# Edge loop of a graph network on one core: order around the turn of exponents, and who makes the factor matrix and one target comparison in four

## What was changed

In front of `to_rows`, TensorE now runs `encode` and `factors`; before, both came behind it. `diag` is made by ScalarE from the identity and the factor, without the subtraction of the identity, so that `node_scale` takes `1 - first` in place of 1 as its second operand; ScalarE makes that column too (`others`). Of every four pairs' target comparisons, ScalarE makes one, in two operations (a Square of the difference, then a Relu of one less it), three passes ahead.

```diff
+        by_scalar = lambda g: g >= SELECTED and g % 4 == 3
+        by_vector = lambda g: g + 1 - max(0, (g - 3) // 4)
...
             def first_edge(ch):
-                act.wait_ge(oht_made, 4 * ch + 1)
-                nc.scalar.copy(first[:, ch % 4:ch % 4 + 1], oht[:, 2 * ch % OT, 0:1]).then_inc(first_kept, 1)
+                act.wait_ge(oht_made, by_vector(4 * ch))
+                head_edge = oht[:, 2 * ch % OT, 0:1]
+                nc.scalar.copy(first[:, ch % 4:ch % 4 + 1], head_edge).then_inc(first_kept, 1)
+                nc.scalar.activation(others[:, ch % 4:ch % 4 + 1], head_edge, ACT.Identity, bias=c.ones[:, 0:1], scale=-1.0).then_inc(first_kept, 1)
+
+            def select(g):
+                half, y = divmod(g, 2)
+                act.wait_ge(rel_loaded[half % OT], (half // OT + 1) * 16)
+                part = oht[:, half % OT, 2 * y * UE:2 * (y + 1) * UE]
+                nc.scalar.activation(part, part, ACT.Square, bias=c.iota_p[:, :], scale=-1.0).then_inc(oht_squared, 1)
+                act.wait_ge(oht_squared, 2 * (g // 4) - 1)
+                nc.scalar.activation(part, part, ACT.Relu, bias=c.ones[:, 0:1], scale=-1.0).then_inc(oht_squared, 1)
...
             def factor(ch):
                 act.wait_ge(fall_made, ch + 1)
                 nc.scalar.activation(fall, fall, ACT.Exp).then_inc(factor_made, 1)
+                act.wait_ge(factor_made, ch + 1)
+                if ch:
+                    act.wait_ge(factored, ch)
+                nc.scalar.activation(diag, c.ident[0:H, 0:H], ACT.Identity, scale=fall).then_inc(diag_made, 1)
...
+                if t % CS == 3 and by_scalar((t + 3) // 2) and t + 3 < SLOTS:
+                    select((t + 3) // 2)
                 for ch in due(t, 7):
                     factor(ch)
...
                     aggregate(a)
-                for ch in due(t, 8):
-                    to_rows(ch)
-                    factors(ch)
                 for ch in due(t, 2):
                     to_edges(ch)
                 for ch in due(t, 6):
                     chain(ch)
                 if t % 2 == 0 and t // 2 + 1 < SLOTS // 2:
                     encode(t // 2 + 1)
+                for ch in due(t, 8):
+                    factors(ch)
+                    to_rows(ch)
...
-            def fall_factors(ch):
-                dve.wait_ge(factor_made, ch + 1)
-                eye = c.ident[0:H, 0:H]
-                nc.vector.scalar_tensor_tensor(diag, eye, fall, eye, ALU.mult, ALU.subtract).then_inc(diag_made, 1)
-
             def node_scale(ch):
                 dve.wait_ge(factored, ch + 1)
-                dve.wait_ge(first_kept, ch + 1)
-                nc.vector.tensor_scalar(scale, ps[:, SM, 0:H], first[:, ch % 4:ch % 4 + 1], 1.0, ALU.mult, ALU.add).then_inc(scale_made, 1)
+                dve.wait_ge(first_kept, 2 * ch + 2)
+                nc.vector.tensor_scalar(scale, ps[:, SM, 0:H], first[:, ch % 4:ch % 4 + 1], others[:, ch % 4:ch % 4 + 1], ALU.mult, ALU.add).then_inc(scale_made, 1)
...
                 for ch in due(t, 7):
-                    fall_factors(ch)
                     shift(ch)
...
-                if t % CS in AHEAD_OF and SELECTED * 2 <= t + AHEAD_OF[t % CS] < SLOTS:
+                if t % CS in AHEAD_OF and SELECTED * 2 <= t + AHEAD_OF[t % CS] < SLOTS and not by_scalar((t + AHEAD_OF[t % CS]) // 2):
                     select((t + AHEAD_OF[t % CS]) // 2)
```

More of the change, by code:

```diff
@@ L604, in edges @@
             nc, ctx, "g_hj", "g_relu", "g_square", "g_oh", "g_redtaken", "g_leaky", "g_factor", "g_exp", "g_sources", "g_first")
-        (oht_made, prod_made, msg_made, acc_made, alpha_made, scanned, ends_made, chain_scanned, fall_made,
+        (oht_made, oht_squared, prod_made, msg_made, acc_made, alpha_made, scanned, ends_made, chain_scanned, fall_made,
          joined, shifted, diag_made, scale_made, rescaled, cleared, ends_listed, rows_in) = semaphores(
-            nc, ctx, "g_oht", "g_prod", "g_msg", "g_acc", "g_alpha", "g_scanned", "g_ends", "g_cscanned", "g_fall",
+            nc, ctx, "g_oht", "g_ohsq", "g_prod", "g_msg", "g_acc", "g_alpha", "g_scanned", "g_ends", "g_cscanned", "g_fall",
             "g_joined", "g_shifted", "g_diag", "g_scale", "g_rescaled", "g_cleared", "g_endl", "g_rowsin")
@@ L637, in edges @@
         scale = take(H)
-        first = take(4)
+        first, others = take(4), take(4)
         heads = slice(0, H)
@@ L687, in targets @@
                     sp.wait_ge(hd_done, 4 * (half - OT + 1))
-                    sp.wait_ge(first_kept, (half - OT) // 2 + 1)
+                    sp.wait_ge(first_kept, 2 * ((half - OT) // 2 + 1))
                 sp.dma_start(oht[:, half % OT, :].rearrange("p (s e) -> p s e", e=UE), d.rel[1 + half * 4:1 + half * 4 + 4, :].partition_broadcast(P)
@@ L852, in expand @@
                 if x == 0:
-                    pe.wait_ge(oht_made, s // 2 + 1)
+                    if by_scalar(s // 2):
+                        pe.wait_ge(oht_squared, 2 * (s // 8))
+                    else:
+                        pe.wait_ge(oht_made, by_vector(s // 2))
                     pe.wait_ge(hj_made, s + 2)
```

## The program it belongs to

```python
h = (x @ W.T).reshape(n, H, D)                       # H = 8 heads, D = 32
alpha = einsum(h[src], a_src) + einsum(h[dst], a_dst)
enc = relu(edge_attr @ edge_W.T + edge_b).reshape(-1, H, D)
alpha = alpha + sum(enc * h[dst], axis=-1)
alpha = where(alpha >= 0, alpha, 0.2 * alpha)
amax = segment_max(alpha, dst)
ex = exp(alpha - amax[dst])
out = segment_sum(h[src] * ex / segment_sum(ex, dst)[dst], dst) + bias
```

## Baseline

| | |
|---|---|
| median of 3 runs | 2135.27 us |
| the profiled execution | 2136.66 us |
| its span | 2134.9 us |
| PE busy over the span | 2013.6 us (94%) |
| DVE busy over the span | 1536.1 us (72%) |
| ACT busy over the span | 1263.8 us (59%) |
| POOL busy over the span | 1187.4 us (56%) |
| mean granted TensorE clock | 0.976 |

### Its profile

How to read it: one execution, slowest core, us unless ns; L and a number is a source line. 1 busy time by engine, 2 the same in 40 slices (tenths; PEclk the granted TensorE clock), 3 DMA queues, 4 the chain that set the end, 5 groups by cost and what they waited for, 6 DMA issues and landing times. The chain is left out here.

```text
span 2134.9 us, 40901 instructions
## 1 busy us (share of the span) xinstructions
PE 2013.6 (94%) x11612; PEld 1589.1 (74%) x11612; DVE 1536.1 (72%) x3567; ACT 1263.8 (59%) x3674; POOL 1187.4 (56%) x1125
## 2 busy tenths in 40 slices
PE   7799999999999999999999676899999999999997
PEld 6566666666666666666666434899999999999996
DVE  7289999999999999999999897544444444444442
ACT  4688788787878878878877565432332332333322
POOL 1377777776776666666666000355555555555553
PEclk9899999999999999999999877999999999999999
DMA  9766565555555555555554678222222222222221
GB/s 254 229 191 175 175 182 172 173 176 161 170 175 162 166 170 162 157 168 159 157 164 141 236 253 195 43 38 39 36 38 38 36 40 36 36 40 36 38 38 23
DMA packets 160559, 270.95 MB, mean 127 GB/s; under 512 B 36239, under 2 KB 114864, under 8 KB 160211
## 3 DMA queue, kind: packets, MB, share of 16 engines
q0 software_dynamic: 61920, 139.45, 27.3%
q1 hardware_dynamic: 89706, 121.22, 18.7%
q10 hardware_dynamic: 8712, 7.65, 1.1%
HBM read 231.06 MB, written 37.17 MB: 126 GB/s over the span
## 5 line engine op out<-in xcount | busy, mean ns | idle before, releaser
L676 POOL DMA_INDIRECT arena<-h_tab,src x784 | 761.0, 971 | 380.0 <-issue 222.3
L1670 ACT ACTIVATE arena<-psum,arena 128x128 f32<-128x128 f32 x840 | 240.1, 368 | 519.6 <-PE psum L1620 519.6
L858 PE MATMUL psum<-arena 128*128 128x256 f32 x1760 | 479.4, 396 | 1.3 <-issue 1.3
L879 PE MATMUL psum<-arena 128*128 128x264 f32 x1760 | 476.3, 394 | 2.7 <-DVE arena L973 2.6
L1620 PEld LDWEIGHTS psum<-arena 128*128 128x128 f32 x3360 | 394.3, 193 | 7.5 <-issue 2.2
L1620 PE MATMUL psum<-arena 128*128 128x128 f32 x3360 | 394.9, 276 | 1.8 <-DVE arena L1692 1.8
L879 PEld LDWEIGHTS psum<-arena 128*128 128x128 f32 x1760 | 321.3, 190 | 99.8 <-issue 50.0
L1636 PE MATMUL psum<-arena 128*128 x1680 | 379.8, 379 | 0.0
L858 PEld LDWEIGHTS psum<-arena 128*128 128x128 f32 x1760 | 318.6, 191 | 82.2 <-issue 28.1
L1582 POOL DMA_INDIRECT out_rows<-arena,src x105 | 212.9, 2027 | 247.7 <-DVE arena L1705 244.7
L1636 PEld LDWEIGHTS psum<-arena 128*128 128x128 f32 x1680 | 311.1, 190 | 38.0
(11 more groups left out here) (230 smaller groups left out, 1850.2 us busy)
## 6 DMA issues: line engine op xcount, KB each, us to landing
arena<-rel_list SPq DMA_DIRECT2D x110, 512.0 KB
arena<-in_W SPq DMA_DIRECT2D x16, 1024.0 KB, 12.1
arena<-h_tab,src POOLq DMA_INDIRECT x784
arena<-ea_slots SPq DMA_DIRECT2D x440, 27.0 KB
arena<-in_x SPq DMA_DIRECT2D x12, 896.0 KB, 8.3
h_tab<-arena SPq DMA_DIRECT2D x6, 952.0 KB, 7.6
out_rows<-arena SPq DMA_DIRECT2D x5, 896.0 KB, 5.4
xn<-arena ACTq DMA_DIRECT2D x5, 896.0 KB, 6.8
```

The source lines that it names most:

```text
L676: pool.indirect_dma_start(rows[:, (p % RING * U + k) * TW:(p % RING * U + k + 1) * TW], None, d.h_tab[:, :], bass.IndirectOffsetOnAxis(ap= ...
L858: last = nc.tensor.matmul(ps[:, HDT + x, y * UE:(y + 1) * UE], hj[:, (s // 2 * 2 + y) % HJ, x * P:(x + 1) * P], oht[:, half % OT, (u + y) ...
L879: last = nc.tensor.matmul(ps[:, AGG + a % 2, 0:HS], oh[:, a % OH, k, :], msg[:, a % MSG, k, :], start=(k == 0), stop=(k == U - 1))
L1670: last = nc.scalar.activation(hT[:, b, h * P:(h + 1) * P], ps[:, UP + 2 * b + half, h % 4 * P:(h % 4 + 1) * P], ACT.Gelu, bias=b1_now[:, b ...
```

## On the chip

Change in run time: -0.37%.

The changed kernel took 2128.76 us (median of 12 runs, 2125.12 to 2131.89) beside 2135.94 us for the kernel before (12 runs, 2133.34 to 2137.43): ratio 0.9963, 95% interval 0.9956 to 0.997. It is 7.2 us faster, where 20 were forecast. The profiled execution took 2128.02 us, with a mean granted TensorE clock of 0.977 (0.976 before).

The account below looks back on a forecast made before the run. It took TensorE to set the pace: 0.3 us from the order plus 0.1 us from earlier release, 0.4 us over about 53 chunks, 21 us off 2135, giving 2114, stated as 2115 us, range 2100 to 2131.

Parts of the forecast that it names:

- TensorE sets the pace and truly waits once in a chunk.: TensorE, busy 19.66 us of 20, idles only 0.72 us, before the turn's weight load, until VectorE's last message ends.
- The 0.3 us in a chunk, 16 of the 21 us, that I booked for the order: With encoding and factors ahead of the turn, turn to expansion takes 0.3 us instead of 0.60: 0.3 us per chunk.
- VectorE's last message, its multiplication of gathered rows by the exponents, comes 0.2 us earlier, and half of that, 0.1 us, is left.: VectorE loses the 0.21 us factor matrix before the message; the exponent ends at 705.06, not 704.92, leaving 0.1 us.
- The comparison taken from VectorE brings nothing by itself.: VectorE's 0.49 us comparison falls where VectorE later waits for TensorE again, so removing it gains nothing.
- ScalarE has room for 1.8 us in a chunk.: ScalarE gains two operations of 0.72 us and three small ones, about 1.8 us, reaching some 17.8 of 20.
- About 53 chunks.: The 0.4 us gained in a chunk repeats over about 53 chunks, making 21 us.
- Beyond the 0.4 us in a chunk TensorE's own queue bounds.: After the 0.4 us per chunk, 21 us in all, TensorE's own queue allows no further gain.

## Afterwards

### Why the prediction was right in its direction and wrong in its size

The main cause of the shorter chunk: one VectorE instruction of 0.21 us, the factor matrix, left the stretch between the scan of tile ends, which waits for TensorE's `chain`, and the product (VectorE's multiplication of an expanded slot by the encoding), for which TensorE's next expansion waits. That stretch shrank from 4.60 to 4.45 us and the chunk from 20.04 to 19.91; over 53 chunks that is 6.9 us, beside 7.2 measured. The other way round, with a comparison that takes 0.40 us of the queue moved from behind that product into the stretch, and no work added, a chunk grew by 0.39 us (19.91 to 20.30) and the kernel took 2148.42 us. What is less sure is that the factor matrix did all of it: taken off VectorE alone, in TensorE's old order, it gave a chunk of 19.91 us in the trace but a median of 2133.59 us (ratio 0.9984, 0.9975 to 0.9993), by the medians under half of the gain; with the new order too, 2129.58 us. In the old order an exponent that came late held up the expansion by 0.27 to 0.32 us in 4 of 53 chunks. The rest of the difference stays open.

- *TensorE sets the pace and truly waits once in a chunk.* This is the step that failed. The turn is TensorE's transposition of the exponents (`to_rows`). The wait seen, 0.72 us in front of it, was real, but behind it hid a second one: the next expansion waited for VectorE's product, which ended at 705.85, 0.05 us before the expansion's start at 705.90. I read the 0.60 us from the turn to the expansion as queue work that could be moved away. With only the order changed the kernel took 2135.99 us (ratio 1.0003), and TensorE stood 0.46 us idle in front of the expansion until the product had ended. The 0.3 us in a chunk, 16 of the 21 us, that I booked for the order were worth nothing by themselves. What the traces show of its use is that, with the factor matrix gone from VectorE, a late exponent no longer holds up the expansion.
- *VectorE's last message, its multiplication of gathered rows by the exponents, comes 0.2 us earlier, and half of that, 0.1 us, is left.* The direction and nearly the size were right, for another reason: not the message but the product behind it in the same queue was what TensorE waited for, and it came 0.15 us earlier behind the scan (the chunk shrank by 0.13 us, where 0.1 was booked). The exponent was not 0.14 us later, as forecast: from `chain`'s start it ended after 4.70 us before and 4.68 after. With the factor matrix alone moved and the old order it did come later, after 4.88 us (699.46 to 704.34), and the turn followed it at 704.39.
- *The comparison taken from VectorE brings nothing by itself.* Right by the trace. With all comparisons back on VectorE a chunk took 19.89 us, against 19.91 with ScalarE's share, where nearly all of the freed time was lost before the next rescaling (1.65 us from the product ahead of it, 1.27 before). With VectorE's next comparison, that of pass 4, made in the freed place in pass 2, a chunk took 19.89 us too, and VectorE waited 0.40 us for TensorE at the scan. A share of some 2 us isn't excluded by the medians (2129.58 us with all comparisons on VectorE, 2128.76 with the full change).
- *ScalarE has room for 1.8 us in a chunk.* Right: its busy time rose from 16.02 to 17.74 us in 20, and no encoding waited for it. (The small operations added are two, `diag` and `others`, not three.)
- *About 53 chunks.* Near enough, though it doesn't fit the 950 us given for the repeating part, which hold 47. In the trace before there are 54 intervals between the first `chain` at 117.72 us and the last at 1197.74.
- *Beyond the 0.4 us in a chunk TensorE's own queue bounds.* I worked this floor out from TensorE's queue alone. A check was at hand: for each thing TensorE starts, the end of what it depends on. The busy share of 19.66 us in 20 had settled me on TensorE. The Trainium skill, page "Trainium Kernel Development and Optimization", section Performance Expectations, calls matmul busy time a bad metric for how close a kernel is to roofline, because matmuls are pipelined. This case's trace agrees: PE was busy 19.84 us of 20 after the change with an expansion held up 0.35 us in every chunk, and PEld 13.85.

### What to carry to other kernels

When an instruction's wait is removed, look at what comes next in the same queue, and compare its start with the end of everything it depends on: in this kernel a wait that ended 0.05 us before the start showed no idle time in the profile and was binding all the same. Two engines that both look full can be one loop of two stretches; work counts in the stretch where each engine is on the path, and there by what it takes of the engine's queue. Moving one instruction across the border of such a stretch, with no work added or removed, finds out more cheaply than a sum of busy times on which side of it the time lies.

### What the runs showed of the hardware

- A VectorE instruction was worth somewhat less than its busy time: the factor matrix, 8x8, was busy 0.21 us, and its absence shortened the queue by 0.15 us. The comparison of 128x512, busy 0.48 us, took 0.40 us of the queue. The rest, 0.06 and 0.08 us, overlapped with a neighbour.
- TensorE's next weight load started 0.05 to 0.06 us behind the end of VectorE's product that it waited for, in the chunks shown of four kernels (705.85 to 705.90, 703.31 to 703.37, 710.98 to 711.03, 713.58 to 713.64).
- The weight load of `encode` stood 0.34 us idle with no releaser in the profile where it followed an aggregation (702.56 in the kernel after). What that time is, no run here shows.
